# Turning the normalized rows by DMA instead of on TensorE in a vision transformer block with a recurrence

### Which function is being tuned?

```python
h = einsum('bnp,dp->bnd', patches(x), W) + b            # tokens, 256 wide
z = layernorm(h)
q, k, v = split(z @ W_qkv.T)                            # 16 heads of 64
dots = q @ k.T * 256 ** -0.5
dots = where(dots >= 6th largest of the row, dots, -max)
out = softmax(dots) @ relu(v)
h = h + out @ W_out.T + b_out
z = layernorm(h)
for t in range(64):                                     # over the images
    f, i = sigmoid(z[t] @ wf.T + c @ uf.T + bf), sigmoid(z[t] @ wi.T + c @ ui.T + bi)
    c = f * c + i * tanh(z[t] @ wc.T + c @ uc.T + bc)
h = h + tanh(z @ wo.T + c @ uo.T + bo)
```

### Which lines change?

Before, TensorE turned the f32 rows of two pairs with four transposes into a PSUM bank, and ScalarE and VectorE made the f16 halves from there. After, ScalarE and VectorE make the halves from the normalized rows in SBUF, in a buffer of two slots, and SyncE issues two DMA transposes (one for each pair, both halves in it) into the buffer of turned rows. z1 has two slots instead of three. The attention weights and the own rows are still turned on TensorE. The state rows of the end lie in the x buffer now. All orders of steps are new, and the DMA transposes stand in SyncE's list as z0 to z15.

```diff
+TB = 2
-LOADS = ("x0 x1 tok0 tok1 tokb v0 x2 x3 v1 x4 x5 own0 q0 x6 own1 q1 own2 k0 k1 x7 out0 x8 own3 out1 ffn0 own4 x9 x10 "
+LOADS = ("x0 tok0 tokb tok1 x1 x2 x3 x4 v0 v1 own0 x5 q0 z0 q1 k0 z1 k1 own1 x6 out0 own2 z2 x7 out1 x8 own3 x9 ffn0 "
+         "ffn1 rec0 x10 small z3 x11 rec1 own4 x12 x13 own5 own6 z4 x14 own7 own8 z5 x15 x16 z6 own9 x17 own10 x18 x19 "
...
 ORDER = {
     "pe": (
-        "embed:0:0 embed:0:1 embed:0:2 embed:1:0 embed:1:1 embed:1:2 embed:2:0 embed:2:1 embed:2:2 embed:3:0 turn:0 "
-        "embed:3:1 embed:3:2 values:0:0 values:0:1 embed:4:0 embed:4:1 embed:4:2 values:1:0 turn:1 values:1:1 embed:5:0 "
+        "embed:0:0 embed:0:1 embed:0:2 embed:1:0 embed:1:1 embed:1:2 embed:2:0 embed:2:1 embed:2:2 embed:3:0 embed:3:1 "
+        "embed:3:2 embed:4:0 embed:4:1 embed:4:2 embed:5:0 embed:5:1 embed:5:2 values:0:0 values:0:1 values:1:0 query:0:0 "
...
-        z1 = sb("z1", [P, PB, 2, DIM])
+        z1 = sb("z1", [P, TB, 2, DIM])
+        z1h = sb("z1_halves", [P, TB, 2, 2, DIM], F16)
+        z1hs = [z1h[:, :, :, n, :] for n in range(2)]
-        zt = halves("zt", [P, KD, ZB, P])
+        zt = sb("zt", [P, ZB, 2, KD, P], F16)
+        zts = [zt[:, :, n, :, :] for n in range(2)]
-        state_rows = halves("state_rows", [P, KD, P])
+        state_rows = [xf[:, n, 0:KD * P // 2].bitcast(F16).rearrange("p (k t) -> p k t", k=KD) for n in range(2)]
...
+        def turned_through(b):
+
+            return turned[b % TB], 32 * (b // TB + 1)
...
+            def turn(b):                                   # SyncE
+                s = 2 * b % ZB
+                sp.wait_ge(turn_lo, b + 1)
+                if 2 * b + 2 > ZB:
+                    sp.wait_ge(score_done, 2 * b + 2 - ZB)
+                    for hf in range(2):
+                        sp.wait_ge(v_done[hf], 2 * b + 2 - ZB)
+                for n in range(2):
+                    sp.dma_start(zt[:, s + n, :, :, :].rearrange("p l k t -> p (l k) t"),
+                                 z1h[:, b % TB, n, :, :].rearrange("p l d -> p (l d)"), transpose=True
+                                 ).then_inc(turned[b % TB], 16)
...
-            def turn(b):                                   # TensorE
-                pe.wait_ge(z1_ok, 2 * b + 2)
-                take("turn", b)
-                for k in range(KD):
-                    for n in range(2):
-                        at = (2 * k + n) * P
-                        last = pe.transpose(p_turn[:, at:at + P], z1[:, b % PB, n, k * P:(k + 1) * P], ident[:])
-                last.then_inc(turn_done, 1)
...
             def values(p, hf):
-                pe.wait_ge(turn_lo, p // 2 + 1)
+                pe.wait_ge(*turned_through(p // 2))
...
             def normal(b):                                 # ScalarE
                 s = b % PB
                 act.wait_ge(shift1_ok, b + 1)
-                if b >= PB:
-                    act.wait_ge(turn_done, b - PB + 1)
+                if b >= TB:
+                    act.wait_ge(turn_lo, b - TB + 1)
                 for n in range(2):
-                    act.activation(z1[:, s, n, :], h1[:, (2 * b + n) % HB, :], ACT.Identity, bias=shift1[:, s, n:n + 1],
+                    act.activation(z1[:, b % TB, n, :], h1[:, (2 * b + n) % HB, :], ACT.Identity, bias=shift1[:, s, n:n + 1],
                                    scale=rs1[:, s, n:n + 1]).then_inc(z1_ok, 1)
 
             def turn(b):
-                act.wait_ge(turn_done, b + 1)
-                act.activation(turned_place(zt[0], b), turned, ACT.Copy).then_inc(turn_hi, 1)
+                act.wait_ge(z1_ok, 2 * b + 2)
+                if b >= TB:
+                    act.wait_ge(*turned_through(b - TB))
+                act.activation(z1hs[0][:, b % TB, :, :], z1[:, b % TB, :, :], ACT.Copy).then_inc(turn_hi, 1)
...
             def turn(b):                                   # VectorE
                 dve.wait_ge(turn_hi, b + 1)
-                dve.tensor_tensor(turned_place(zt[1], b), turned, turned_place(zt[0], b), ALU.subtract).then_inc(turn_lo, 1)
+                dve.tensor_tensor(z1hs[1][:, b % TB, :, :], z1[:, b % TB, :, :], z1hs[0][:, b % TB, :, :], ALU.subtract
+                                  ).then_inc(turn_lo, 1)
```

More of the change, by code:

```diff
@@ L273 @@
 SCHEDULE = {engine: steps_in(text) for engine, text in ORDER.items()}
-BANKS = {"turn": "t", "turn_own": "t", "turnp": "t", "lay": "t", "score": "a", "attend": "a", "query": "w", "fold": "w",
+BANKS = {"turn_own": "t", "turnp": "t", "lay": "t", "score": "a", "attend": "a", "query": "w", "fold": "w",
          "project": "w", "outx": "w", "state_out": "w"}
@@ L424, in build_program @@
             sem(n) for n in ("embed_done", "h1_ok", "spread1_ok", "ln1", "eps1", "rstd1", "shift1_ok", "z1_ok"))
-        turn_done, turn_hi, turn_lo = sem("turn_done"), sem("turn_hi"), sem("turn_lo")
+        turn_hi, turn_lo = sem("turn_hi"), sem("turn_lo")
+        turned = [sem(f"turned{n}") for n in range(TB)]
         own_done, own_hi, own_lo = sem("own_done"), sem("own_hi"), sem("own_lo")
@@ L445, in read_out @@
             kind, n = step[0], step[1] if len(step) > 1 else 0
-            return {"turn": (turn_lo, n + 1), "turn_own": (own_lo, n + 1), "turnp": (pt_lo, n + 1),
+            return {"turn_own": (own_lo, n + 1), "turnp": (pt_lo, n + 1),
                     "score": (raw_ok, n + 1), "attend": (att_read, n + 1), "query": (query_lo, QUERIES * n + step[-1] + 1),
@@ L495, in _ @@
                     small()
+                elif load.startswith("z"):
+                    turn(int(load[1:]))
                 elif load.startswith("own"):
@@ L623, in values @@
                 for k in range(KD):
-                    last = mm3(p_v[hf][:, :], part(zt, lambda t: t[:, k, p % ZB, :]),
+                    last = mm3(p_v[hf][:, :], part(zts, lambda t: t[:, p % ZB, k, :]),
                                part(vw, lambda t: t[:, k, 512 * hf:512 * hf + 512]), k == 0, k == KD - 1)
@@ L630, in query @@
                 if n == 0:
-                    pe.wait_ge(turn_lo, (Q_FIRST[q] + Q_GROUPS[q]) // 2)
+                    for b in range(Q_FIRST[q] // 2, (Q_FIRST[q] + Q_GROUPS[q]) // 2):
+                        pe.wait_ge(*turned_through(b))
                     if q == 0:
@@ L638, in query @@
                                    part(qw, lambda t: t[:, k, (HP // QUERIES * n + j) * P:(HP // QUERIES * n + j + 1) * P]),
-                                   part(zt, lambda t: t[:, k, s:s + Q_GROUPS[q], :].rearrange(
-                                       "p s (i t) -> p (s i) t", t=TOKENS)[:, :, 0:OWN]), k == 0, k == KD - 1)
+                                   part(zts, lambda t: t[:, s:s + Q_GROUPS[q], k, :].rearrange(
+                                       "p s (i t) -> p s i t", t=TOKENS)[:, :, :, 0:OWN]), k == 0, k == KD - 1)
                 last.then_inc(query_done, 1)
@@ L670, in score @@
                         last = mm3(o, part(qk, lambda t: t[:, q % 2, k, image0 + image, :]),
-                                   part(zt, lambda t: t[:, k, p % ZB, TOKENS * image:TOKENS * image + TOKENS]),
+                                   part(zts, lambda t: t[:, p % ZB, k, TOKENS * image:TOKENS * image + TOKENS]),
                                    k == 0, k == KD - 1)
@@ L797, in _ @@
             pe.wait_ge(ident_ok, 1)
-            parts = {"embed": embed, "turn": turn, "values": values, "query": query, "fold": fold, "score": score,
+            parts = {"embed": embed, "values": values, "query": query, "fold": fold, "score": score,
                      "turnp": turnp, "attend": attend, "project": project, "lay": lay, "turn_own": turn_own, "gates": gates, "outx": outx,
@@ L816, in query_place @@
             return t[:, HP // QUERIES * n:HP // QUERIES * (n + 1), 0:Q_ROWS[q]]
-        turned = p_turn[:, :].rearrange("p (k t) -> p k t", k=KD)
-        def turned_place(t, b):
-            s = 2 * b % ZB
-            return t[:, :, s:s + 2, :].rearrange("p k s t -> p k (s t)")
         def kept_half(u):
@@ L1114, in spread_state @@
                     dve.wait_ge(state_lo_ok, IMAGES + 1)
-                dve.tensor_copy(state_rows[s][:].rearrange("p k (i t) -> p k i t", t=OWN),
+                dve.tensor_copy(state_rows[s].rearrange("p k (i t) -> p k i t", t=OWN),
                                 halves_of[s].unsqueeze(2).broadcast_to([P, KD, P // OWN, OWN])).then_inc(rows_ok, 1)
```

### What does the profiler show before the change?

One profiled execution on the slowest core, in us unless ns is written; L12 is line 12 of the kernel. 1 busy time (PEld: TensorE's weight loads), 2 busy tenths in 40 slices (PEclk: granted clock), 3 DMA queues, 4 the chain that ended last, 5 costly groups with the idle time before them and its releaser, 6 DMA issues.

```text
span 352.0 us, 16756 instructions; the slowest of 8 cores (347.2 to 352.0 us)
## 1 busy us (share of the span) xinstructions
PE 308.4 (88%) x5980; PEld 239.3 (68%) x5980; DVE 252.9 (72%) x914; ACT 199.9 (57%) x520; POOL 147.3 (42%) x346
## 2 busy tenths in 40 slices
PE   0579996889999999999999899999999989998651
PEld 0356665567787876666887778996767867787551
DVE  3446989997788788977377888979877777654424
ACT  3446787868767556866455576647463665441101
POOL 3356449786456515452272674442231113202002
PEclk9998999999999999999999999999999998995555
DMA  7969507434000003040002121001000000000001
GB/s 176 303 195 287 190 4 229 141 94 135 10 7 7 6 11 132 4 139 2 3 7 96 26 75 52 6 7 48 7 3 5 3 6 4 3 4 4 3 3 61
DMA packets 8597, 21.93 MB, mean 62 GB/s; under 512 B 1474, under 2 KB 2626, under 8 KB 8516
## 3 DMA queue, kind: packets, MB, share of 16 engines
q1 hardware_dynamic: 8516, 20.86, 19.2%
HBM read 19.80 MB, written 0.52 MB: 58 GB/s over the span
## 4 chain that ended last, share of the span: by engine, by line
PE 58%; DVE 13%; issue 12%; ACT 6%; POOL 5%; DMA 2%; DVEq 1%; POOLq 0%; ACTq 0%; SPq 0%
PE p_v L581 6%; PE p_v L582 5%; PE p_v L583 5%; PE p_gates L763 5%; PE p_gates L780 4%; PE p_embed L581 3%; PE p_embed L583 3%; PE p_embed L582 3%; PE p_wide L655 3%; DMA stage<-in_tok_w 2%; PE p_attn L581 2%; PE p_attn L583 2%; PE p_wide L581 2%; PE p_wide L583 2%; PE p_wide L582 2%
## 5 line engine op out<-in xcount | busy, mean ns | idle before, releaser
L511 POOL TENSOR_TENSOR xs_lo<-xf,xs_hi 128x256 f16<-128x256 f32 x96 | 64.7, 697 | 47.8 <-ACT xs_hi L841 47.8
L581 PE MATMUL p_embed<-tokw_hi,xs_hi 128*128 128x256 f16 x168 | 46.6, 277 | 15.7 <-DVE tokw_lo L943 12.9
L858 ACT ACTIVATE vn_hi<-p_v 128x512 f16<-128x512 f32 x64 | 38.1, 595 | 28.8 <-PE p_v L583 28.3
L581 PE MATMUL p_v<-vw_hi,zt_hi 128*128 128x512 f16 x128 | 49.2, 385 | 1.5 <-DVE vn_lo L943 1.4
L943 DVE SCALAR_TENSOR_TENSOR vn_lo<-p_v,vn_hi 128x512 f16<-128x512 f32 x64 | 43.5, 684 | 9.7 <-ACT vn_hi L858 8.8
L582 PE MATMUL p_v<-vw_lo,zt_hi 128*128 128x512 f16 x128 | 49.2, 385 | 0.0
L583 PE MATMUL p_v<-vw_hi,zt_lo 128*128 128x512 f16 x128 | 48.9, 382 | 0.0
L583 PE MATMUL p_embed<-tokw_hi,xs_lo 128*128 128x256 f16 x168 | 46.6, 278 | 0.0
L582 PE MATMUL p_embed<-tokw_lo,xs_hi 128*128 128x256 f16 x168 | 46.6, 277 | 0.0
L763 PE MATMUL p_gates<-state_halves,recw_lo 128*128 128x8 f16 x768 | 34.6, 167 | 7.2 <-DVE state_halves L1100 7.0
L763 PEld LDWEIGHTS p_gates<-state_halves,recw_lo 128*128 128x128 f16 x768 | 31.8, 97 | 12.6 <-issue 10.3
(11 more groups left out here) (156 smaller groups left out, 1045.7 us busy)
## 6 DMA issues: line engine op xcount, KB each, us to landing
xf<-in_x SPq DMA_DIRECT2D x32, 384.0 KB, 4.1
stage<-in_v_w SPq DMA_DIRECT2D x2, 512.0 KB, 10.8
hown<-h SPq DMA_DIRECT2D x64, 8.0 KB
stage<-in_q_w SPq DMA_DIRECT2D x2, 512.0 KB, 4.5
stage<-in_k_w SPq DMA_DIRECT2D x2, 512.0 KB, 7.6
stage<-in_out_w SPq DMA_DIRECT2D x2, 512.0 KB, 9.5
stage<-in_ffn_w SPq DMA_DIRECT2D x2, 512.0 KB, 6.7
stage<-in_rec_w SPq DMA_DIRECT2D x2, 512.0 KB, 5.5
```

The costliest lines, as they stand in the source:

```text
L511: pool.tensor_tensor(xs[1][:, p % XS, cut], xf[:, p % XB, cut], xs[0][:, p % XS, cut], ALU.subtract).then_inc(x_lo, 1)
L581: pe.matmul(o, sh, mh, start=start, stop=False, skip_group_check=skip)
L858: act.activation(vn[0][:, p % VB, 512 * hf:512 * hf + 512], p_v[hf][:, :], ACT.Relu).then_inc(v_hi[hf], 1)
```

### How long did it take before?

| | before |
|---|---|
| time, median of 3 runs | 352.8 us (351.52 to 353.93) |
| profiled execution, its own time | 353.62 us |
| span of its slowest core | 352.0 us (cores 347.2 to 352.0) |
| mean granted TensorE clock, by core | 0.939 to 0.951 |
| busy: PE / PEld | 308.4 us (88%) / 239.3 us (68%) |
| busy: DVE / ACT / POOL | 252.9 (72%) / 199.9 (57%) / 147.3 us (42%) |
| DMA moved | 21.93 MB, mean 62 GB/s |
| chain that ended last | PE 58%, DVE 13%, issue 12%, ACT 6%, POOL 5%, DMA 2% |

### What did the forecast say?

TensorE was taken as the limit from 60 to 300 us; 352.8 less 8.5 for removed transposes plus 3.5 for new idle gave about 348 us. Predicted 347.5 us, range 339 to 361.

### What happened to the run time?

Change in run time: +5.8%.

The changed kernel takes 372.8 us (median, 372.3 to 375.5) against 352.9 us before (median of four executions): the ratio is 1.058, 95% interval 1.052 to 1.065, so it is slower by about 20 us. The forecast was 347.5 us and faster. Each ratio is to the kernel before as it was measured beside that run (352.9 to 354.6 us), so times of different runs compare to within a microsecond or two.

A forecast was written before the change was run, and what follows sets the result against it.

The forecast's parts named there:

- The two terms of the sum: Whole kernel: 8.5 us gained by removing TensorE's transposes, 3.5 us lost to new TensorE idle time.
- The charge of 2 to 5 us for the route: Before 40 us, DMA engines full: first turned rows queue behind loads, q1 and k0 held; 2 to 5 us TensorE idle.
- The credit of 7 to 10 us for the 64 transposes: TensorE, mostly where it is full: removing 64 f32 transposes, 9.8 us merged busy time, saves 7 to 10 us.
- That TensorE is the limit from 60 to 300 us: 60 to 300 us: TensorE bounds the kernel, busy 36.4 to 39.5 us of every 40; VectorE has 28 to 35.
- That the halves keep their price: ScalarE's rounding (597 ns) and VectorE's remainder (680 ns) cost the same reading SBUF instead of PSUM.
- some microseconds of latency are covered after 60 us: After 60 us DMA engines have room, and several embeds between normalization and first use cover some microseconds of latency.
- The way to the slower side: SyncE's queue: at ten microseconds per transpose, loads and own rows wait, normalizations stop, TensorE runs dry; about 362 us.

### Why was the prediction wrong?

**The main cause of the 20 us.** It is the DMA route of the turn, not the new order of the other engines. With the DMA transposes left out, all else as in the changed kernel and TensorE reading fixed values in their place, the kernel took 355.7 us, ratio 1.002 (0.997 to 1.006) to the kernel before; with the transposes it takes 372.8 us, ratio 1.058. The difference of the ratios, 0.056, is about 20 us. The part of it that is shown by experiment is time on SyncE's issuing queue. Two transposes take 2.5 us there, two plain copies of the same bytes 1.2 us. With copies the kernel took 358.9 us (a single execution), and ScalarE waited 2.1 us for patches instead of 17.7. With three small DMAs of 16 bytes behind each two copies, which hold SyncE for 1.29 us and move nothing to speak of, it took 366.4 us, and that wait was 16.9 us again. So the late patches come from the queue time, and it holds about half of what a transpose costs over a copy. The chain shows the loop: normalization, halves, two transposes of 1.2 to 1.3 us each, own rows, and only then the patch load. SyncE's share of the chain goes from 0% before to 9%. With the patch loads issued by ScalarE and the transposes kept, that share is 1% and the kernel took 364.5 us, ratio 1.028, so half of the loss is gone; with plain copies the same move brought nothing (358.5 us).

**The two terms of the sum.** I had 8.5 us of gain and 3.5 us of cost. The runs showed a gain of about nothing (ratio 1.002 with a turn that costs nothing) and a cost of about 20 us.

**The charge of 2 to 5 us for the route: the step that failed.** I looked for the cost where DMA engines are full, before 40 us, and for two weight halves held by the first turns. With those weights issued ahead of the first turn the kernel took 369.9 us, ratio 1.046, about 3 us less, with intervals that just meet; with the patch loads moved to ScalarE the same edit brought nothing that shows (364.5 to 364.0 us). So that item was there, and no larger than I had it. What I left out is SyncE's time. It works through its list in order, and each two transposes take 2.5 us there, as soon as the halves are ready, sixteen times over the whole kernel, and what stands behind them goes out that much later. The wait for the halves by itself costs little: with plain copies SyncE waited for them just as long (157.6 us against 151.7) and the kernel was 1.4% above the one before, in which SyncE waited 169.2 us for the rows that it copies.

**The credit of 7 to 10 us for the 64 transposes: it did not arrive, even without the DMA.** With the turn that costs nothing TensorE had 6.6 us less work and 7 us more idle time, most of it between 20 and 60 us, and the sum was nil. I had taken the new lists, laid out so that several embeds stand between a normalization and its first use, as free. They, or the changed buffers that go with them, gave the gain away; the two were not separated. The lists are also needed: with the lists of before and the DMA turn, TensorE waited 48 us for turned rows and the kernel took 418.8 us.

**That TensorE is the limit from 60 to 300 us: right for before, and not kept.** TensorE's idle time rose from 43.6 to 61.5 us. Its busy time did not fall (308.4 to 309.2 us) although 9.8 us of transposes are gone. The same 5,916 matmuls were busy 301.8 us with the turn that costs nothing, so of the 18.4 us between the two spans (352.3 and 370.7 us) 11.0 are idle time and 7.4 are longer times of matmuls. The granted clock shows one place: in 65 to 74 us it is 0.62 of full speed, a mean of its levels of 1.2 and 2.4 GHz, after 9 us in which TensorE was busy only 4.8. A gap there is paid for twice.

**That the halves keep their price, and that some microseconds of latency are covered after 60 us: right.** ScalarE's half took 629 ns instead of 597, VectorE's 692 instead of 680. The transposes landed in 2.5 us in the median, and TensorE waited for them 0.2 us in all.

**The way to the slower side was half right.** I had named that patches and own rows would wait behind each transpose on SyncE's queue, and that is what happened. But I asked for a transpose of ten microseconds before it mattered, and for normalizations stopped by their two buffers. A landing of 2.5 us was enough, with 1.26 us of issue, and the trace has no wait of a normalization for its buffers (its only waits, 13.0 us, are for the shifts that GpSimd works out). What passes through SyncE between the halves and the next patches is a sum: 4.0 to 5.4 us in the chain from 176 to 205 us.

The page "Advanced Engine Details and Errata" of the Trainium skill, section "X-Bar Transpose (TRN2)", says that transpose DMAs are as fast as regular ones. In landing this case nearly agrees, 2.5 us against 2.1 us for a plain copy of the same 128 KB; in time on SyncE's queue it doesn't, 1.26 us against 0.59 us. The same page of the Trainium skill, section "DGE: Hardware vs Software", rates the transpose efficiency of the hardware generator, which serves SyncE's DMAs, as the worse of the two; no run here used the software one.

**What stays open.** With patch loads on ScalarE, copies instead of transposes still brought 6 us (364.5 to 358.5 us), and the small DMAs gave back only half of what copies had saved. Whether the rest is own rows and weights behind the turns on SyncE, or the engines' time for 18,882 packets under 512 B (1,474 before), was not told apart. With the patch loads moved and copies the ratio was 1.011 (1.005 to 1.018), against 1.002 (0.997 to 1.006) for the turn that costs nothing; these intervals just overlap, so a rest there is not shown. Why the changed kernel without its transposes leaves TensorE idle between 20 and 60 us was read from the trace and not tested: it waits 4.5 us more than before for patch halves, and the DMA engines are full from 20 to 40 us (share 1.00, 0.90 before). The kernel before with the new lists (391.3 us) decides nothing, since the turns stood too early in TensorE's list, which waited 17.4 us for normalized rows.

### What carries over to other kernels?

When work moves to a DMA, price the issuing engine's list as an engine: the issue time of each transfer, and every load that goes out behind it once the data is there. Here 1.3 us of issue, sixteen times, decided whether patches were late (16.9 us of waiting against 2.1), while the wait for the data in that list, some 150 us with transposes and with copies alike, did not. Another engine's queue for the loads took half of the loss away. And if a longer latency needs new lists, measure those lists by themselves, with the new operation taken out: here the whole gain was gone before the DMA cost anything.

### What did the runs show of the hardware?

A DMA transpose of 128x512 f16 took 1.26 us of SyncE's queue, a plain copy of the same bytes 0.59 us, and a DMA of 16 bytes still 0.34 us. The 32 transposes made some 17,400 packets more, nearly all under 512 B, and q1's share of the DMA engines rose from 19.2% to 26.0%; with plain copies it was 23.4%. With 1.29 us more of SyncE's time behind each two copies, ScalarE's wait for patches went from 2.1 to 16.9 us.
